# Moving gathered-row picks from the up steps of a mixture layer to the place beside its gate batches

## The chip, the cores and the metric

The kernel runs on the 8 cores of one Trainium2 chip. Each core has five engines with queues of their own: TensorE (PE in the rows; PEld is its weight load), VectorE (DVE), ScalarE (ACT), GpSimd (POOL) and SyncE (SP), which here only issues DMAs. Every core does the whole layer for its own 512 tokens, with no traffic between cores. The metric is the device time of the slowest core, in microseconds (us).

## The reference

Two product-key mixture layers (`ffn`) stand around one state-space branch, each with a residual. The mixtures have 4096 experts; a token takes 8 per head and 4 heads.

```python
q1, q2 = split((x @ Wq).reshape(b, t, H, 2, DK))            # H=4, DK=64
s1, i1 = top_k(einsum(q1, keys[:, :, 0]), 8); s2, i2 = top_k(einsum(q2, keys[:, :, 1]), 8)
final_scores, pk = top_k((s1[..., None] + s2[..., None, :]).reshape(b, t, H, 64), 8)
idx = (i1 * 128 + i2)[pk]
hidden = silu(einsum('btd,bthkd->bthk', x, e_down[idx])) * relu(final_scores)
ffn = einsum('bthk,bthkd->btd', hidden, e_up[idx])

x = x + 0.5 * ffn(layernorm(x)); x = x + branch(layernorm(x)); x = x + 0.5 * ffn(layernorm(x))
```

## The kernel before

The two mixtures are stages s = 0 and 1; between them stands the branch. A core holds 4 token tiles of 128 tokens, and treats them in two ways.

**Tiles 1 to 3** are computed densely over the 32 blocks of 128 experts. 32 *down* steps (`down`, step i) multiply a block's down weights with the tokens: 12 matmuls of 384 columns, because each fp32 operand is split into a rounded high part and a low remainder (high x high, high x low, low x high). ScalarE applies silu (`silu`). 32 *up* steps (`up`, step u) multiply the hidden values with the block's up weights: 9 matmuls of 512 columns. The last TAIL = 2 up steps stand at the end, token tile by token tile. Both kinds of weights pass through a ring of NW = 6 slots: SP loads two items into one of two `raw` buffers, ScalarE rounds them (`weights_high`), and GpSimd or VectorE makes the remainder (`weights_low`). GpSimd does it for the down steps of stage 0 up to item 33, VectorE for the up steps; in stage 1 the down weights' remainders come back from memory.

Which experts a token picked becomes a gate per token and expert. That is done in 12 *batches* of 8 tokens per lane group, at the down steps `GATES_AT` = 8, 9, 11, 13, 15, 16, 18, 20, 22, 23, 25, 27. For batch n VectorE compares (`one_hots`: eq, gated1, hot2), ScalarE expands gated1 into hot1 (`place_values`, four copies), TensorE multiplies hot2 with hot1 (`gates`, 8 small products into O), ScalarE copies the gates of blocks not yet computed into hid (`gates_copy`), and VectorE multiplies those already computed (`gates_mult`). one-hots and gates have two buffers each, so VectorE is one batch ahead of TensorE. Blocks that come between are multiplied with their gate by GpSimd or, from step 23, VectorE (`gate`).

**Tile 0** is computed by *picks*: 33 rows per token, each a gathered row of the table (down and up weights of one expert, 4 KB per token), of which pick 0 is one fixed row. GpSimd gathers a row (`gather`, an indirect DMA into one of NROW = 5 buffers, which must have been freed by the `add` of the pick five before), VectorE takes the product with x and its sum (`project`), ScalarE does silu and the weight (`pick_hidden`, two short activations), VectorE adds the weighted up row to the sum (`add`). For the first EARLY_PICKS = 4 picks, x and the sum lie in SBUF (xs0, acc); after the last gate batch they lie in PSUM (xs_p, acc_p), whose banks the gates and iota used until then.

Every engine runs its instructions in the order in which they are written here; the semaphores alone tie them together. 4 picks stand beside the gate batches 8 to 11, 4 in the last four down steps (AHEAD = 4, steps 28 to 31), and 25 in up steps 0 to 24, one in each. On VectorE a gate batch is comparisons n, multiply n - 1, add n - 9, project n - 8:

```python
one_hots(s, *divmod(n, NB))
if n:
    gates_mult(s, *divmod(n - 1, NB))
if n > EARLY:
    add(s, n - EARLY - 1)
if n >= EARLY:
    project(s, n - EARLY)
```

## Time and profile before

| | us |
|---|---|
| three runs | 420.55, 422.28, 428.78 (median 422.28) |
| profiled execution | 420.32 |
| its span on the slowest core (core 5) | 418.8 |
| spans of the eight cores | 413.9 to 418.8 |
| busy, of the span | PE 91%, PEld 81%, DVE 80%, ACT 54%, POOL 56% |

A busy time is the time in which an engine had an instruction in hand; a share of it over the whole span mixes stages with different limits. Times inside the trace are counted from the first instruction of core 5. In stage 0 the first gate multiply starts at 54.8 us, the up steps at 134.1, the branch at 212.5; in stage 1 the first gate multiply starts at 267.7 and the up steps at 341.0.

### The profile page before, as it was taken

To read this page: it belongs to the slowest core of one execution; us is meant where nothing else is said; L and a number is where in the kernel's file an instruction comes from. 1 tells how busy PE (TensorE), PEld (TensorE's weight loads), DVE (VectorE), ACT (ScalarE), POOL (GpSimd) and SP (SyncE) were. 2 spreads that over 40 slices of the span, in tenths; PEclk is the share of its full clock that TensorE was granted. 3 is DMA by queue.
4 is the path that set the end of the run, shared out by engine and by line. 5 is a ranking of instruction groups with operands and counts; after the bars stand their busy time and mean duration, and the time that the engine had idled before them with its cause. 6 is when DMAs were issued, how large, how long until landed. Compare 5 with 4: busy or idle time off the path is not lost.

```text
span 418.8 us, 8569 instructions; the slowest of 8 cores (413.9 to 418.8 us)
## 1 busy us (share of the span) xinstructions
PE 381.8 (91%) x2173; PEld 340.7 (81%) x2173; DVE 336.4 (80%) x843; ACT 227.7 (54%) x573; POOL 232.8 (56%) x242
## 2 busy tenths in 40 slices
PE   6798998989979899998989989999999999989886
PEld 6798988999979676776766989999999887767765
DVE  3679997865469999999866689977654798999995
ACT  2323567685746566566432314777776565655651
POOL 2676654996866788988411100105141358888962
PEclk9898999999999999999989999999999999999999
DMA  6605881865436445556540223737553532644542
GB/s 175 169 1 173 247 280 40 261 212 177 129 116 179 146 152 160 168 179 185 165 147 0 82 72 109 258 100 236 175 161 112 190 116 78 183 129 126 162 138 100
DMA packets 30064, 62.67 MB, mean 150 GB/s; under 512 B 9682, under 2 KB 10322, under 8 KB 30016
## 3 DMA queue, kind: packets, MB, share of 16 engines
q1 hardware_dynamic: 20512, 54.05, 40.9%
q0 software_dynamic: 9504, 8.08, 7.3%
q8 instruction: 18, 0.29, 0.3%
q14 instruction: 30, 0.25, 0.2%
HBM read 79.21 MB, written 9.44 MB: 212 GB/s over the span
## 4 chain that ended last, share of the span: by engine, by line
PE 40%; DVE 23%; issue 17%; ACT 8%; DMA 5%; POOL 5%; DVEq 1%; ACTq 0%; POOLq 0%; SPq 0%
PE B L1008 22%; PE O L1008 6%; PE O L1056 6%; DVE w L885 4%; DVE B L855 4%; DMA rows<-experts,idx 4%; DVE rows L839 4%; ACT w L510 3%; ACT hot L548 2%; PE O L1143 1%; DVE i L722 1%; DVE hid L862 1%; DMA raw<-weights 1%; PE O L1121 1%; DVE v L713 1%
## 5 line engine op out<-in xcount | busy, mean ns | idle before, releaser
L1008 PE MATMUL O<-w,hs 128*128 128x512 f32 x576 | 137.6, 394 | 11.3 <-DVE hs L868 8.0
L1008 PE MATMUL B<-xT,w 128*128 128x384 f32 x768 | 140.5, 339 | 0.0
L1008 PEld LDWEIGHTS O<-w,hs 128*128 128x128 f32 x576 | 106.0, 188 | 41.6 <-issue 20.3
L1008 PEld LDWEIGHTS B<-xT,w 128*128 128x128 f32 x768 | 133.2, 189 | 0.0
L411 POOL DMA_INDIRECT rows<-experts,idx x64 | 77.9, 1217 | 58.9 <-DVE s L749 37.5
L510 ACT CAST w<-raw 128x512 fp32r<-128x512 f32 x128 | 78.5, 618 | 18.9 <-DMA raw<-weights 18.3
L390 POOL TENSOR_TENSOR w<-raw,w 128x512 fp32r<-128x512 f32 x36 | 47.1, 1318 | 41.2 <-ACT w L510 40.9
L397 POOL TENSOR_TENSOR hs<-hid,hs 128x384 fp32r<-128x384 f32 x56 | 58.6, 1051 | 10.5 <-ACT hs L587 9.5
L885 DVE TENSOR_TENSOR w<-raw,w 128x512 fp32r<-128x512 f32 x60 | 62.6, 1043 | 1.2 <-ACT w L510 1.2
L1056 PE MATMUL O<-hot 128*128 128x128 f32 x384 | 47.4, 277 | 8.8 <-ACT hot L548 8.8
L1056 PEld LDWEIGHTS O<-hot 128*128 128x128 f32 x384 | 45.5, 192 | 11.5 <-issue 11.4
L548 ACT COPY hot<-gated 32x256 f32<-32x256 f32 x96 | 38.7, 403 | 23.3 <-DVE gated L821 22.5
L877 DVE TENSOR_TENSOR hid<-hid,O 128x288 f32<-128x288 f32 (+2 forms) x24 | 16.5, 686 | 35.5 <-ACT hid L538 21.8
L855 DVE SCALAR_TENSOR_TENSOR B<-rows,hval,B 128x512 f32<-128x512 f32 x56 | 41.6, 743 | 1.7 <-ACT hval L558 1.7
L555 ACT ACTIVATE hval<-hval 128x1 f32<-128x1 f32 x66 | 13.4, 203 | 50.2 <-DVE rows L839 50.2
L839 DVE SCALAR_TENSOR_TENSOR rows<-rows,O 128x512 f32<-128x512 f32 x58 | 39.1, 674 | 0.2 <-DMA rows<-experts,idx 0.2
L448 POOL TENSOR_TENSOR hid<-hid,tmp 128x128 f32<-128x128 f32 (+1 forms) x28 | 17.4, 640 | 32.3 <-ACT hid L538 29.3
L587 ACT CAST hs<-hid 128x384 fp32r<-128x384 f32 x64 | 32.0, 503 | 0.1
L1008 PE MATMUL B<-xT,wq 128*128 128x256 f32 x192 | 25.8, 296 | 5.2 <-DVE xT L691 5.2
L1008 PEld LDWEIGHTS B<-xT,wq 128*128 128x128 f32 x192 | 24.9, 203 | 6.6 <-issue 6.6
L826 DVE TENSOR_TENSOR hot<-B,pick 128x1024 f32<-128x1024 f32 x24 | 29.0, 1206 | 0.0
L566 ACT ACTIVATE tmp<-B 128x384 f32<-128x384 f32 (+2 forms) x46 | 18.0, 392 | 19.9 <-PE B L1008 11.4
(100 smaller groups left out, 373.1 us busy)
## 6 DMA issues: line engine op xcount, KB each, us to landing
raw<-weights SPq DMA_DIRECT2D x64, 512.0 KB, 4.0
lows<-w SPq DMA_DIRECT2D x16, 512.0 KB, 5.2
w<-lows SPq DMA_DIRECT2D x16, 512.0 KB, 5.1
xres<-x SPq DMA_DIRECT2D x4, 256.0 KB, 6.0
hid<-query_weights SPq DMA_DIRECT2D x2, 512.0 KB, 8.5
rows<-last_expert POOLq DMA_DIRECT2D x2, 512.0 KB, 3.9
rows<-experts,idx POOLq DMA_INDIRECT x64, 4.2
y<-xres SPq DMA_DIRECT2D x4, 256.0 KB, 2.0
```

Of the source, the lines that this page charges most:

```text
L390: pool.tensor_tensor(slot[:, L, :], raw[:, n // 2 % NR, n % 2, :], slot[:, H, :].bitcast(F32), ALU.subtract).then_inc(split_pool, 1)
L397: pool.tensor_tensor(slot[:, L, :], hid[:, u, :], slot[:, H, :].bitcast(F32), ALU.subtract).then_inc(hid_low_pool, 1)
L411: pool.indirect_dma_start(slot, None, experts_d, bass.IndirectOffsetOnAxis(ap=idx[:, k - 1:k], axis=0), bounds_check=last_expert, oob_is_e ...
L510: act.copy(w[:, n % NW, H, :], raw[:, p % NR, n % 2, :]).then_inc(w_high, 1)
L548: ins = act.copy(hot1[rows_of, n % 2, q, :, :], gated1[rows_of, n % 2, :, :])
L587: act.copy(hs[:, u % NH, H, :], hid[:, u, :]).then_inc(hid_high, 1)
L826: dve.tensor_tensor(hot2[:, n % 2, :, :], iota_p.unsqueeze(1).to_broadcast([P, GB, P]), picks[:, 1, :].unsqueeze(2).to_broadcast([P, GB, P ...
L839: dve.scalar_tensor_tensor(out=down_row, in0=down_row, scalar=1.0, in1=xs_row, op0=ALU.mult, op1=ALU.mult, accum_out=hval[:, 0, k:k + 1]). ...
L855: dve.scalar_tensor_tensor(out=sum_out, in0=up_row, scalar=hval[:, 2, k:k + 1], in1=sum_in, op0=ALU.mult, op1=ALU.add).then_inc(added, 1)
L885: dve.tensor_tensor(slot[:, L, :], raw[:, n // 2 % NR, n % 2, :], slot[:, H, :].bitcast(F32), ALU.subtract).then_inc(split_dve, 1)
L1008: ins = pe.matmul(out, lhs(a), rhs(b), start=first and k == 0, stop=last and k == 2)
L1056: ins = pe.matmul(out[:, g, :], hot2[:, n % 2, g, :], hot1[:, n % 2, :, g, :], start=True, stop=True)
```

## The change

The picks before the up steps are given by a table, PICKS_IN, one number per gate batch and stage: in stage 0 one pick in each of the batches 4 to 7 and two in each of 8 to 11 (12), in stage 1 one in each of 3 to 7 and two in each of 8 to 11 (13). With the 4 of the last down steps that leaves 17 and 16 picks for the up steps; they are spread over 29 steps (pick j of them at step j x 29 // 17 or 16). On VectorE the adds and projects of a batch now stand between the comparisons of the next batch and the multiply with this one's gates; on ScalarE a pick's activations stand between `place_values` and `gates_copy`. `gather_step` gives each gather a place in GpSimd's order: one step after the gate batch (or step) in which the pick that used its buffer is projected.

```diff
-EARLY = 8
-EARLY_PICKS = BATCHES - EARLY
-DOWN_PICKS = EARLY_PICKS + AHEAD
-GATHER_AT = GATES_AT[2]
+PICKS_IN = ((0, 0, 0, 0, 1, 1, 1, 1, 2, 2, 2, 2), (0, 0, 0, 1, 1, 1, 1, 1, 2, 2, 2, 2))
+EARLY_PICKS = [sum(batches) for batches in PICKS_IN]
+DOWN_PICKS = [picks + AHEAD for picks in EARLY_PICKS]
+UP_SPAN = 29
...
+def picks_by_turn(s):
+    left = PICKS - DOWN_PICKS[s]
+    counts = list(PICKS_IN[s]) + [1] * AHEAD
+    counts += [sum(j * UP_SPAN // left == u for j in range(left)) for u in range(STEPS)]
+    firsts = [sum(counts[:turn]) for turn in range(len(counts))]
+    return [list(range(first, first + count)) for first, count in zip(firsts, counts)]
...
+def turn_step(turn):
+    return GATES_AT[turn] if turn < BATCHES else AHEAD_AT + turn - BATCHES
+
+def gather_step(s, k):
     if k < NROW:
-        return GATHER_AT + k
-    if k - NROW + 1 < EARLY_PICKS:
-        return GATES_AT[k - NROW + 1 + EARLY] + 1
-    return AHEAD_AT + 1 + k - NROW - (EARLY_PICKS - 1)
+        first = next(turn for turn, picks in enumerate(TURNS[s]) if picks)
+        return GATES_AT[first - 3] + 1 + k
+    turn = next(turn for turn, picks in enumerate(TURNS[s]) if k - NROW in picks)
+    return turn_step(turn if turn < BATCHES - 1 else turn + 1) + 1
...
 
-                        if (n := t * NB + b) > EARLY:
-                            pick_hidden(s, n - EARLY - 1)
                         if t * NB + b + 1 < BATCHES:
                             place_values(s, t * NB + b + 1)
+                        for k in picks_in(s, t * NB + b):
+                            pick_hidden(s, k)
                         gates_copy(s, t, b)
...
 
                     one_hots(s, *divmod(n, NB))
+                    for k in picks_in(s, n - 1):
+                        add(s, k)
+                    for k in picks_in(s, n):
+                        project(s, k)
                     if n:
                         gates_mult(s, *divmod(n - 1, NB))
-                    if n > EARLY:
-                        add(s, n - EARLY - 1)
-                    if n >= EARLY:
-                        project(s, n - EARLY)
...
 
-                    if DOWN_PICKS + u < PICKS:
-                        project(s, DOWN_PICKS + u)
+                    for k in picks_in(s, BATCHES + AHEAD + u):
+                        project(s, k)
                     if u + NW < STEPS:
                         weights_low(s * ITEMS + STEPS + NW + u)
-                    if 0 < u <= PICKS - DOWN_PICKS:
-                        add(s, DOWN_PICKS + u - 1)
+                    for k in picks_in(s, BATCHES + AHEAD + u - 1) if u else []:
+                        add(s, k)
```

VectorE in stage 0, the comparisons of batch 10 and what follows, with the semaphores that each instruction waits for. B, gated and hot are the comparisons, hid<-hid,O is the multiply with gates, acc the add, rows,hval the project. Before:

```order
L815 TENSOR_TENSOR B<-B,pick 128x256 [waits value_done]
L821 TENSOR_TENSOR gated<-B,pick 128x256 [waits eq_done,placed]
L826 TENSOR_TENSOR hot<-B,pick 128x1024 [waits g_mm]
L877 TENSOR_TENSOR hid<-hid,O 128x23x4x8 [waits silu_done,g_copy]
L855 SCALAR_TENSOR_TENSOR acc<-rows,hval,acc 128x512 [waits weighted,added]
L839 SCALAR_TENSOR_TENSOR rows,hval<-rows,xs 128x512 [waits gathered2]
```

The same place now:

```order
L837 TENSOR_TENSOR B<-B,pick 128x256 [waits value_done]
L843 TENSOR_TENSOR gated<-B,pick 128x256 [waits eq_done,placed]
L848 TENSOR_TENSOR hot<-B,pick 128x1024 [waits g_mm]
L877 SCALAR_TENSOR_TENSOR acc<-rows,hval,acc 128x512 [waits weighted,added] x2
L861 SCALAR_TENSOR_TENSOR rows,hval<-rows,xs 128x512 [waits gathered3]
L861 SCALAR_TENSOR_TENSOR rows,hval<-rows,xs 128x512 [waits gathered4]
L899 TENSOR_TENSOR hid<-hid,O 128x23x4x8 [waits silu_done,g_copy]
```

Two adds (picks 6 and 7) and two projects (picks 8 and 9, the latter in row buffer 4) stand ahead of the multiply with batch 9's gates, where one add and one project stood behind it.

ScalarE in stage 0, batch 9 (down step 23). hot<-gated is the expansion for batch 10, the two hval rows are a pick, hid<-O is the gates' copy, tmp<-B the silu of step 23, w<-raw the rounding of item 29. Before:

```order
L555 ACTIVATE hval<-hval 128x1 [waits projected]
L558 ACTIVATE hval<-hval,share 128x1 [waits merge_c,pick_silu]
L548 COPY hot<-gated 32x256 [waits value_done,g_mm]
L548 COPY hot<-gated 32x256 x3
L538 COPY hid<-O 128x9x4x8 [waits g_mm]
L566 ACTIVATE tmp<-B 128x384 [waits used,gate_pool]
L510 CAST w<-raw 128x512 [waits raw_in0,used]
```

The same place now:

```order
L569 COPY hot<-gated 32x256 [waits value_done,g_mm]
L569 COPY hot<-gated 32x256 x3
L576 ACTIVATE hval<-hval 128x1 [waits projected]
L579 ACTIVATE hval<-hval,share 128x1 [waits merge_c,pick_silu]
L576 ACTIVATE hval<-hval 128x1 [waits projected]
L579 ACTIVATE hval<-hval,share 128x1 [waits merge_c,pick_silu]
L559 COPY hid<-O 128x9x4x8 [waits g_mm]
L587 ACTIVATE tmp<-B 128x384 [waits used,gate_pool]
L531 CAST w<-raw 128x512 [waits raw_in0,used]
```

The pick that stood ahead of the expansion is gone from there, and two stand between the expansion and the copy.

GpSimd in stage 0, down steps 21 to 24. w<-raw,w is the remainder of item i + 6 (it waits for ScalarE's rounding of it), hid<-hid,tmp the gate multiply of step i - 1, rows<-experts a gather, fw the branch's matrix. Before:

```order
L390 TENSOR_TENSOR w<-raw,w 128x512
L448 TENSOR_TENSOR hid<-hid,tmp 128x256
L425 TENSOR_SCALAR fw<-fw,fac 64x32 x4
L428 TENSOR_TENSOR fw<-fw 64x64
L390 TENSOR_TENSOR w<-raw,w 128x512
L448 TENSOR_TENSOR hid<-hid,tmp 128x256
L390 TENSOR_TENSOR w<-raw,w 128x512
L448 TENSOR_TENSOR hid<-hid,tmp 128x256
L390 TENSOR_TENSOR w<-raw,w 128x512
L411 DMA rows<-experts,idx 128x1024
```

The same place now:

```order
L411 TENSOR_TENSOR w<-raw,w 128x512
L469 TENSOR_TENSOR hid<-hid,tmp 128x256
L432 DMA rows<-experts,idx 128x1024
L446 TENSOR_SCALAR fw<-fw,fac 64x32 x4
L449 TENSOR_TENSOR fw<-fw 64x64
L411 TENSOR_TENSOR w<-raw,w 128x512
L469 TENSOR_TENSOR hid<-hid,tmp 128x256
L411 TENSOR_TENSOR w<-raw,w 128x512
L469 TENSOR_TENSOR hid<-hid,tmp 128x256
L432 DMA rows<-experts,idx 128x1024 x2
L411 TENSOR_TENSOR w<-raw,w 128x512
L432 DMA rows<-experts,idx 128x1024 x2
```

Here the gather of pick 8 stands in step 21, those of picks 9 and 10 at the end of step 23, behind that step's remainder and gate multiply, and those of 11 and 12 in step 24, where one gather (pick 5) stood.

## Rows read from the trace of the kernel before

**Rows 1.** Busy time by stretch, up phase of stage 0; then clock, DMA share, GB/s.

```profile
146.00:205.00 59.00, 55.31 (x234) 42.60 (x234) 58.15 (x103) 37.24 (x104) 49.94 (x43) 1.00 0.53 162
```

**Rows 2.** VectorE's timeline, stage 0, the adds of two up steps: start, duration, instruction.

```profile
157.33 0.74 DVE L855 SCALAR_TENSOR_TENSOR B<-rows,hval,B 128x512 f32<-128x512 f32 x1
...
159.83 0.74 DVE L855 SCALAR_TENSOR_TENSOR B<-rows,hval,B 128x512 f32<-128x512 f32 x1
```

**Rows 3.** TensorE's timeline, up phases of both stages; in brackets the idle time before.

```profile
140.01 4.67 PE L1008 MATMUL O<-w,hs 128*128 128x512 f32 x18 [1.23 <-POOL hs L397]
...
176.39 1.07 PE L1106 MATMUL B<-M,fw 64*64 64x512 f32 x2
...
196.83 11.17 PE L1008 MATMUL O<-w,hs 128*128 128x512 f32 x48 [1.25 <-DVE hs L868]
...
346.45 12.82 PE L1008 MATMUL O<-w,hs 128*128 128x512 f32 x54 [1.19 <-POOL hs L397]
...
403.06 12.50 PE L1008 MATMUL O<-w,hs 128*128 128x512 f32 x54 [1.25 <-DVE hs L868]
```

**Rows 4.** TensorE's timeline, stage 0: the gate multiplies of batches 5, 9, 10, 11.

```profile
84.82 2.02 PE L1056 MATMUL O<-hot 128*128 128x128 f32 x16 [1.74 <-ACT hot L548]
...
107.27 2.02 PE L1056 MATMUL O<-hot 128*128 128x128 f32 x16 [0.50 <-ACT hot L548]
...
113.31 1.95 PE L1056 MATMUL O<-hot 128*128 128x128 f32 x16
...
121.87 2.02 PE L1056 MATMUL O<-hot 128*128 128x128 f32 x16 [2.44 <-ACT hot L548]
```

**Rows 5.** Groups by shape, VectorE's adds and projects: busy us, mean ns of one.

```profile
L855 DVE SCALAR_TENSOR_TENSOR B<-rows,hval,B 128x512 f32<-128x512 f32 x56 | 41.6, 743 | 1.7 <-ACT hval L558 1.7
L839 DVE SCALAR_TENSOR_TENSOR rows<-rows,O 128x512 f32<-128x512 f32 x58 | 39.1, 674 | 0.2 <-DMA rows<-experts,idx 0.2
...
L839 DVE SCALAR_TENSOR_TENSOR rows<-rows,xs 128x512 f32<-128x512 f32 x8 | 6.6, 824 | 0.0
L855 DVE SCALAR_TENSOR_TENSOR acc<-rows,hval,acc 128x512 f32<-128x512 f32 x6 | 6.4, 1068 | 6.3 <-ACT hval L558 6.3
```

**Rows 6.** Timeline of all engines at the join of the stages.

```profile
209.57 1.14 ACT L510 CAST w<-raw 128x512 fp32r<-128x512 f32 x2 [4.62 <-DMA raw<-weights]
...
212.50 1.86 PE L1121 MATMUL O<-hid 128*64 128x128 f32 x8 [2.02 <-ACT hid L641]
```

**Rows 7.** ScalarE's timeline, stage 0: expansions of batches 10 and 11, a pick between.

```profile
111.33 1.66 ACT L548 COPY hot<-gated 32x256 f32<-32x256 f32 x4 [2.29 <-DVE gated L821]
...
115.24 0.20 ACT L555 ACTIVATE hval<-hval 128x1 f32<-128x1 f32 x1
...
119.97 1.65 ACT L548 COPY hot<-gated 32x256 f32<-32x256 f32 x4 [4.14 <-DVE gated L821]
```

**Rows 8.** VectorE's timeline, stage 0, batch 10: multiply with gates, add, project.

```profile
113.51 0.92 DVE L877 TENSOR_TENSOR hid<-hid,O 128x736 f32<-128x736 f32 x1 [1.19 <-ACT hid L538]
116.02 1.16 DVE L855 SCALAR_TENSOR_TENSOR acc<-rows,hval,acc 128x512 f32<-128x512 f32 x1 [1.59 <-ACT hval L558]
117.10 1.78 DVE L839 SCALAR_TENSOR_TENSOR rows<-rows,xs 128x512 f32<-128x512 f32 x1
```

**Rows 9.** GpSimd's timeline, stage 0: a gather of step 12, the gate multiply of step 23.

```profile
76.87 1.09 POOL L411 DMA_INDIRECT rows<-experts,idx  x1 [0.18 <-issue]
...
115.90 0.72 POOL L448 TENSOR_TENSOR hid<-hid,tmp 128x256 f32<-128x256 f32 x1
```

**Rows 10.** Groups of the page: the second activation of a pick, mean ns.

```profile
L558 ACT ACTIVATE hval<-hval,share 128x1 f32<-128x1 f32 x66 | 19.5, 296 | 6.4 <-ACT hval L555 0.4
```

**Rows 11.** DMA issues of the page: count, KB each, median us from issue to landing.

```profile
raw<-weights SPq DMA_DIRECT2D x64, 512.0 KB, 4.0
...
rows<-experts,idx POOLq DMA_INDIRECT x64, 4.2
```

**Rows 12.** Busy time by stretch, branch of stage 0; the granted clock follows POOL.

```profile
212.60:216.00 3.40, 3.40 (x16) 3.07 (x17) 2.28 (x6) 0.26 (x1) 1.10 (x2) 0.50 0.72 257
```

More of the change, by code:

```diff
@@ L68, in hidden_beside, with picks_in @@
     return [v for v in range(AHEAD if u == 0 else u + LEAD, u + LEAD + 1) if v < STEPS]
-def gather_step(k):
+def picks_by_turn(s):
+    left = PICKS - DOWN_PICKS[s]
+    counts = list(PICKS_IN[s]) + [1] * AHEAD
+    counts += [sum(j * UP_SPAN // left == u for j in range(left)) for u in range(STEPS)]
+    assert sum(counts) == PICKS
+    firsts = [sum(counts[:turn]) for turn in range(len(counts))]
+    return [list(range(first, first + count)) for first, count in zip(firsts, counts)]
+TURNS = [picks_by_turn(s) for s in range(STAGES)]
+def picks_in(s, turn):
+    return TURNS[s][turn] if turn >= 0 else []
+def turn_step(turn):
+    return GATES_AT[turn] if turn < BATCHES else AHEAD_AT + turn - BATCHES
+def gather_step(s, k):
     if k < NROW:
-        return GATHER_AT + k
-    if k - NROW + 1 < EARLY_PICKS:
-        return GATES_AT[k - NROW + 1 + EARLY] + 1
-    return AHEAD_AT + 1 + k - NROW - (EARLY_PICKS - 1)
+        first = next(turn for turn, picks in enumerate(TURNS[s]) if picks)
+        return GATES_AT[first - 3] + 1 + k
+    turn = next(turn for turn, picks in enumerate(TURNS[s]) if k - NROW in picks)
+    return turn_step(turn if turn < BATCHES - 1 else turn + 1) + 1
 def gated_first(i):
@@ L437, in gathers @@
                 for k in range(PICKS):
-                    if gather_step(k) == step:
+                    if gather_step(s, k) == step:
                         gather(s, k)
@@ L632, in _ @@
                         weights_high(n)
[L633 to L634 removed]
+                    for k in picks_in(s, BATCHES + AHEAD + u):
+                        pick_hidden(s, k)
                 if s + 1 == STAGES:
@@ L948, in _ @@
                     weights_low(s * ITEMS + AHEAD_AT + NW + k)
-                    add(s, EARLY_PICKS + k - 1)
-                    project(s, EARLY_PICKS + k)
-                add(s, DOWN_PICKS - 1)
+                    for j in picks_in(s, BATCHES + k - 1):
+                        add(s, j)
+                    project(s, EARLY_PICKS[s] + k)
+                add(s, DOWN_PICKS[s] - 1)
                 gate(s, STEPS - 1)
```

18 lines of the change are left out of this document (9 added, 9 removed).

## The prediction

> **What bounds the kernel now.** I read the busy time by stretch first, then the rows of single engines in the two up phases and the two stretches of gate batches, then the join between the stages. In the up phase VectorE is busy 58.15 of 59.00 us [rows 1]: it, and not TensorE, sets the pace. One up step of VectorE (one pick's add and project and one weight remainder) repeats every 2.50 us, from 157.33 to 159.83 [rows 2]. TensorE alone needs 12.50 us for 54 matmuls, which is 6 steps of 2.083 us: the last row of [rows 3] is such a run without a wait. So every up step loses 0.2 to 0.4 us to VectorE. In stage 0 the 28 steps from 140.01 to the 36th matmul of the row at 196.83 (the last 12 of its 48 belong to the tails: 196.83 + 11.17 x 36 / 48 = 205.2) take 65.2 us; in stage 1 the 30 steps from 346.45 to 403.06 + 12.50 = 415.56 take 69.1 us [rows 3].
>
> Beside the gates TensorE is nearly full, but it does wait: 1.74, 0.50 and 2.44 us ahead of the gate multiplies of batches 5, 9 and 11 of stage 0 [rows 4], each time for ScalarE's expansion of the first one-hots (tile hot). That expansion waits for VectorE's comparisons of the same batch and, through ScalarE's silu, in stage 0 also for GpSimd's gate multiplies.
>
> **What the change takes out of the up phase.** 8 picks of 25 leave stage 0's up steps and 9 of 25 leave stage 1's. A pick costs VectorE 0.743 + 0.674 = 1.42 us there [rows 5], so 2.50 - 1.42 = 1.1 us is left for a step without one. 17 picks over 30 steps make (17 x 2.50 + 13 x 1.1) / 30 = 1.9 us a step, below TensorE's 2.083: TensorE becomes the bound. Stage 0's 28 steps then take 28 x 2.083 = 58.3, plus the products of the state matrix, which VectorE's pace hid and TensorE's does not (1.07 us for the last two [rows 3], some 1.4 with the two before): 59.7 instead of 65.2, 5.5 saved. Stage 1's 30 take 62.5 instead of 69.1: 6.6 saved. I take 1.0 and 0.8 off these: k = 0 of the last four down steps now holds two adds, which moves the second gather of step 29 and the hidden remainder behind it by about half a microsecond, and steps 0 and 1 both hold a pick (5.0 us of VectorE against 4.2 of TensorE) before any slack has been built. So **-4.5 and -5.8** (bounds -5.5 to -3.5, -6.6 to -4.6).
>
> **The join of the stages.** ScalarE sat idle 4.62 us for the first pair of the next stage's weights, and TensorE then waited 2.02 us for ScalarE [rows 6]. That load is issued behind VectorE's last weight remainder, which was the last thing a late VectorE did. With VectorE no longer late the load starts some five microseconds sooner, and the wait goes: **-2.0** (bounds -2.5 to -0.5).
>
> **What stands beside the gates.** In the new order VectorE does comparisons n+1, the adds of turn n, the projects of turn n+1, then the multiply with batch n's gates. ScalarE does the two activations of a pick between expansion n+1 and the copy of gates n. How long is one turn, from one expansion to the next? In the old rows it runs from 111.33 to 119.97, 8.64 us, but 115.24 - 112.99 of that (112.99 is 111.33 + 1.66, the four copies) is the delay until ScalarE came to the pick, which it now takes at once: 8.64 - 2.25 = 6.4 us with one pick [rows 7]. In that turn both of the pick's VectorE instructions were slow, 1.16 and 1.78 us [rows 8]; at the up phase's 0.743 and 0.674 it is about 4.9. The next pick adds 1.42, or 1.07 + 0.82 = 1.9 at the means beside the gates [rows 5]. So a turn of one pick takes 4.9 to 6.4 us and one of two 6.3 to 8.5, where TensorE goes from one gate multiply to the next in 6.04 when nothing holds it (107.27 to 113.31) [rows 4]. One pick fits, two do not.
>
> Why the means differ: the sum and x lie in SBUF beside the gates (1068 and 824 ns) and in PSUM in the up phase (743 and 674 ns) [rows 5]. The Trainium skill (SBUF — State Buffer, Who interferes with whom) says that a VectorE instruction with two SBUF inputs contends with a GpSimd instruction that reads SBUF. By that rule each of the four instructions of a two-pick turn could be held, which would put every turn at the upper bound of 8.5 and the sum near (c) below. The rows agree that there is contention; the sum goes by their means.
>
> Stage 0, batch by batch:
> - Batch 5. GpSimd's queue now has one more gather (1.09 us, and 0.18 before it [rows 9]) ahead of the four gate multiplies of step 13, which release ScalarE's silu, its expansion and so the wait of 1.74 at 84.82 [rows 4]: **+1.2**.
> - Batches 6 to 9. Three turns of one pick eat the slack; ScalarE then comes late to step 20, where the silu of step 21 waits for GpSimd's multiply of step 16 in any case, and the expansion of batch 9 follows it. **+2** (0 if the turns are short, 3.6 if each is 6.4).
> - Batch 10. A turn of two picks, 7.8, against 6.04: **+1.8** (0.8 to 2.4).
> - Batch 11, the largest term. Pick 9 is projected in this turn and needs the row buffer of pick 4. Its gather stands in GpSimd's queue at step 23, behind the weight remainder and the gate multiply of that step, and the weight remainder waits for ScalarE's rounding of step 23, which comes after the whole of ScalarE's batch 9. In the old rows it takes 115.90 + 0.72 - 111.33 = 5.3 us from the start of the expansion to the end of that gate multiply [rows 7, 9]. Two picks on ScalarE add 2 x (0.20 + 0.30) = 1.0 [rows 7, 10], the gather lands 4.2 us after its issue [rows 11] and has 0.18 before it: the project starts 10.7 us after the expansion of batch 10 began, some 6 later than VectorE is ready for it. Behind it on VectorE stand the multiply with batch 9's gates and the comparisons of batch 11, for which ScalarE and then TensorE wait. Then 0.7 for the project, 0.9 for the multiply with batch 9's gates [rows 8], 1.1 for the comparisons up to the expansion (117.10 + 1.78 = 118.88 to 119.97), and 1.9 from there to TensorE (119.97 to 121.87) [rows 4, 7, 8]: 15.3 us after the expansion. Batch 10's own gate multiply begins 2.0 after it (113.31 - 111.33), so the distance is 13.3 us instead of 8.56: **+4.7**. Without this wait the distance would be that of a turn, 7.8.
> - TensorE may come back from a long wait at the lower clock: after the wait at 212.50 the granted clock was 0.50, the lower level of 1.2 GHz, for 3.40 us [rows 12], so 1.7 us of work lost. It isn't certain here: **+0.8** (0 to 1.7).
>
> Sum for the gates of stage 0: +10.5 (6.7 to 13.6). In stage 1 GpSimd does no weight remainder before step 26, so the gathers go out as soon as their buffer is free, and the project of a turn finds its row landed. What is left are the turns of two picks, which a slack of one expansion nearly covers: **+0.8** (0 to 3).
>
> **The sum.** -4.5 - 5.8 - 2.0 + 10.5 + 0.8 = -1.0 us on the profiled execution, 420.32 us (span 418.8 and 1.5 around it): 419.3. The runs shown have a median of 422.28, the two lower ones lie at 420.55 and 422.28, 0.2 and 2 us above the profiled one. So I say **420 us**. All bounds on one side would give 412 and 428.
>
> **Rivals.** (a) *The gather is no wait.* If pick 9's row has landed when VectorE comes to it, because ScalarE reaches its rounding of step 23 earlier than I put it, batch 11 follows batch 10 after about 7 us and even the old 2.44 of waiting shrinks: 5.5 us less than with the wait (13.3 - 7.8), 0.8 less for the clock, which is 413, and with short turns 3 less again, 410; I take 412. For it: the other gathers of the stage all land in time by the same count, so one step's shift would do. Against: the order of the queue is fixed, and each link has its row. (b) *The up steps do not get shorter*, and the kernel is slower. The two raw buffers form a loop: load (4.0 us [rows 11]), two roundings on ScalarE, two remainders on VectorE, next load into the same buffer. TensorE's pace leaves it 4 x 2.083 = 8.33 us; in the old pace it had 4 x 2.40. My count of the loop is 4.0 + 1.4 + 0.6 + 1.3 with up to 1.4 of a pick between, 7.3 to 8.7. It decides from 8.33 on; only if it stayed near 9.6 would the whole 10.3 us of gain be lost: 430. (c) *The turns are longer than the rows say*, every add and project beside the gates slowed as the worst were (1.78 and 1.16): then both stages end at their upper bounds, +13.6 and +3, and the sum is 425.
>
> **How the numbers follow.** About 2% is what a measurement of this kernel can tell from no change: 8.4 us. I give the forecast 0.62, (a) 0.18, (b) 0.08, (c) 0.12. The range takes the forecast with its bounds, most of (a) and (c): **412 to 427**. Faster by over 2% needs (a) with short turns, or the forecast with every bound on the good side: 0.15; slower by over 2% needs (b) or the end of (c), 0.10; within 2%, 0.75.
>
> **What the new profile would show.** Right: up steps of 12.5 to 12.8 us for 54 matmuls with VectorE under 95% busy; no wait of 2 us at the first product of the branch; a VectorE wait of some 6 us for rows<-experts in the last batches of stage 0 with TensorE idle 5 to 8 us ahead of batch 11's gate multiply there, and none in stage 1. The step on batch 11 is wrong if that wait is absent; the step on the up phase is wrong if 54 matmuls still take over 14 us; the price of the turns is wrong if stage 1's gate multiplies stretch too. A core that falls to the lower clock elsewhere would move the total by 1.7 us either way.

## The result, and the profile after

The changed kernel is slower: 450.0 us median (449.12 to 454.43, 4 runs) against 424.91 for the kernel before (420.55 to 428.78), a ratio of 1.072 with a 95% interval of 1.057 to 1.087. 420 was forecast, with 427 as the upper end. One thing is needed to read these numbers: in the runs on this chip a core's mean granted clock was 0.845 to 0.984, with 0.81 over long stretches, while on another chip the same program had means of 0.957 and more, but for two cores of one run (0.912 and 0.922), and took 440 us, 1.044 [1.039, 1.049] of the kernel before. Those 440 are what the steps below explain.

From the profile page of the changed kernel (its slowest core), then windows of its up phases on two cores (busy us of PE, PEld, DVE, ACT, POOL; granted clock, DMA share, GB/s):

```profile
span 452.8 us, 8569 instructions; the slowest of 8 cores (443.8 to 452.8 us)
...
PE 419.8 (93%) x2173; PEld 382.2 (84%) x2173; DVE 346.1 (76%) x843; ACT 226.4 (50%) x573; POOL 230.7 (51%) x242
```

```profile
162.00:221.00 59.00, 59.00 (x222) 47.53 (x222) 48.96 (x80) 33.38 (x87) 39.29 (x36) 0.81 0.48 152
```

```profile
370.00:400.00 30.00, 27.61 (x117) 21.57 (x117) 24.69 (x43) 15.56 (x42) 22.20 (x22) 1.00 0.39 121
```

And of the kernel before, a window of stage 1's up phase on its slowest core, which was not shown above:

```profile
346.45:376.40 29.95, 27.74 (x117) 21.53 (x118) 28.41 (x53) 17.97 (x51) 26.07 (x23) 1.00 0.44 134
```

VectorE fell from 58.15 of 59 us [rows 1] to 48.96: the picks did leave the up phase. But on core 2 TensorE fills all of it at 0.81 and does 222 multiplies where it did 234. On core 7, in stage 1 and at full clock, it does 117 in 30.00 us where the kernel before did 117 in 29.95: VectorE is busy 24.69 us instead of 28.41, and that bought nothing there.

The gate multiplies of batches 5, 9, 10 and 11 of stage 0 on core 2, which answer to [rows 4]:

```profile
85.05 2.78 PE L1079 MATMUL O<-hot 128*128 128x128 f32 x16 [3.11 <-ACT hot L569]
...
114.80 3.75 PE L1079 MATMUL O<-hot 128*128 128x128 f32 x16 [6.20 <-ACT hot L569]
123.41 1.95 PE L1079 MATMUL O<-hot 128*128 128x128 f32 x16
137.71 3.46 PE L1079 MATMUL O<-hot 128*128 128x128 f32 x16 [8.19 <-ACT hot L569]
```

The wait of 8.19 ahead of batch 11 is the one forecast (5 to 8). The one of 6.20 ahead of batch 9 is not. Timeline of VectorE and GpSimd ahead of each, same core (start, duration, instruction, idle time before it):

```profile
103.70 0.68 DVE L861 SCALAR_TENSOR_TENSOR rows<-rows,xs 128x512 f32<-128x512 f32 x1
...
104.31 6.91 DVE L861 SCALAR_TENSOR_TENSOR rows<-rows,xs 128x512 f32<-128x512 f32 x1
104.74 1.28 POOL L411 TENSOR_TENSOR w<-raw,w 128x512 fp32r<-128x512 f32 x1
105.97 2.80 POOL L469 TENSOR_TENSOR hid<-hid,tmp 128x256 f32<-128x256 f32 x4
...
108.73 1.25 POOL L411 TENSOR_TENSOR w<-raw,w 128x512 fp32r<-128x512 f32 x1
109.95 0.71 POOL L469 TENSOR_TENSOR hid<-hid,tmp 128x256 f32<-128x256 f32 x1
...
133.20 0.69 DVE L861 SCALAR_TENSOR_TENSOR rows<-rows,xs 128x512 f32<-128x512 f32 x1 [7.35 <-DMA rows<-experts,idx]
```

These are two different losses. At 133.20 VectorE sat idle 7.35 us for the row of pick 9: that is the late gather of the forecast. At 104.31 it was *busy*, by the record, for 6.91 us with a project that takes 0.68: the second project of the first two-pick turn. Over those 6.91 us GpSimd ran seven instructions, from 104.74 to 110.66 (109.95 + 0.71), without a gap, and the project ended 0.56 us after them. The old 1.78 us of [rows 8] is the same thing in small: that project ended at 118.88, 0.55 us after the one GpSimd instruction that it had met.

```profile
116.59 1.74 POOL L390 TENSOR_TENSOR w<-raw,w 128x512 fp32r<-128x512 f32 x1
```

In the groups of the profile page, which answer to [rows 5], a mean hides it:

```profile
L861 DVE SCALAR_TENSOR_TENSOR rows<-rows,xs 128x512 f32<-128x512 f32 x25 | 26.8, 1094 | 9.9 <-DMA rows<-experts,idx 7.3
...
L877 DVE SCALAR_TENSOR_TENSOR acc<-rows,hval,acc 128x512 f32<-128x512 f32 x23 | 17.6, 765 | 19.5 <-ACT hval L579 18.6
```

A third loss came with these waits: TensorE came back from them at half clock. On the second chip the stretch from the first gate multiply of stage 0 to its up steps holds 20.5 us at a granted clock of 0.50 (the lower level, 1.2 GHz) on a mean core, where the kernel before has 3.0; TensorE was busy for 12.7 us of that, and 2.9 before. Two windows of core 5 there, behind the long project and behind the late row:

```profile
115.70:122.40 6.70, 3.74 (x17) 3.77 (x18) 4.96 (x8) 3.74 (x12) 3.44 (x7) 0.50 0.45 158
136.20:146.30 10.10, 4.64 (x20) 4.67 (x21) 7.41 (x13) 5.11 (x16) 3.68 (x4) 0.50 0.13 36
```

It shows in the rows above too: 16 gate multiplies behind the two waits take 3.75 and 3.46 us, and 1.95 at 123.41. Half of the busy time, 6.4 us instead of 1.5, is the work so lost: up to 4.9 us more than before, an estimate, which lies inside the distances between the batches below.

Where the time goes, stage by stage. The numbers are the times between the starts of TensorE's gate multiplies, of its first up multiply and of its first branch product, as means over the eight cores, in us; the up phase of stage 1 runs to the end of its last up multiply. "change" is the changed kernel on the second chip; the other columns are experiments, told below.

```
                        before change early_rows all_three thin_up order_alone six_nine_again
st. 0 batches 0 to 4      24.3   24.1       24.9      24.0    24.3        24.9           24.7
      batches 4 to 6      12.3   15.4       13.8      15.3    10.9        10.9           11.0
      batches 6 to 8      11.9   12.1       12.4      12.4    11.9        11.9           11.9
      batch 8 to 9         4.5   10.1        9.2       7.4     6.7         6.4            7.1
      batch 9 to 10        6.0    8.3        8.2       8.2     7.4         7.3            7.4
      batch 10 to 11       8.5   14.8        8.1       8.8     6.0         6.0            6.0
      batch 11 to up      13.3   14.4       13.1      13.5    12.2        12.2           12.6
      up phase, to branch 77.0   74.2       76.3      73.4    73.8        76.4           75.1
branch, to st. 1 batch 0  53.8   54.0       54.0      54.1    54.0        53.9           54.2
st. 1 batches 0 to 8      43.5   43.5       43.5      43.7    43.5        43.5           43.7
      batch 8 to up       29.9   33.0       33.2      34.1    28.0        28.0           29.7
      up phase            74.4   72.7       73.2      70.4    68.4        73.1           69.9
span                     416.3  434.1      426.6     422.7   404.2       411.4          411.8
```

### The profile page after: what moved, and what is told of

It is laid out like the page before. It is cut to its first block, busy times and chain, and to the rows that moved or that the text cites. A ratio compares the mean times of both kernels' runs of the same rounds, so it can differ in the third digit from the quotient of the medians.

```text
span 452.8 us, 8569 instructions; the slowest of 8 cores (443.8 to 452.8 us)
## 1 busy us (share of the span) xinstructions
PE 419.8 (93%) x2173; PEld 382.2 (84%) x2173; DVE 346.1 (76%) x843; ACT 226.4 (50%) x573; POOL 230.7 (51%) x242
## 4 chain that ended last, share of the span: by engine, by line
PE 71%; DVE 11%; issue 7%; ACT 4%; DMA 3%; POOL 2%; SPq 1%; DVEq 0%; ACTq 0%; POOLq 0%
PE O L1031 35%; PE B L1031 25%; PE O L1079 7%; DVE rows L861 3%; ACT hot L569 2%; DMA xres<-x 2%; DVE i L744 1%; DMA rows<-experts,idx 1%; PE O L1144 1%; POOL w L411 1%; DVE v L735 1%; DVE hid L899 1%; PE B L1152 1%; PE B L1157 1%; DVE xT L713 1%
## 5 line engine op out<-in xcount | busy, mean ns | idle before, releaser
L1031 PE MATMUL O<-w,hs 128*128 128x512 f32 x576 | 153.0, 434 | 0.1
L1031 PE MATMUL B<-xT,w 128*128 128x384 f32 x768 | 152.4, 360 | 0.0
L1031 PEld LDWEIGHTS O<-w,hs 128*128 128x128 f32 x576 | 125.0, 218 | 26.8 <-issue 1.9
L1031 PEld LDWEIGHTS B<-xT,w 128*128 128x128 f32 x768 | 145.0, 208 | 0.0
L432 POOL DMA_INDIRECT rows<-experts,idx x64 | 73.2, 1144 | 82.2 <-DVE s L771 39.1
L1079 PE MATMUL O<-hot 128*128 128x128 f32 x384 | 55.6, 307 | 19.3 <-ACT hot L569 19.3
L1079 PEld LDWEIGHTS O<-hot 128*128 128x128 f32 x384 | 53.8, 220 | 21.3 <-issue 21.3
L576 ACT ACTIVATE hval<-hval 128x1 f32<-128x1 f32 x66 | 13.3, 201 | 50.2 <-DVE rows L861 49.8
L861 DVE SCALAR_TENSOR_TENSOR rows<-rows,xs 128x512 f32<-128x512 f32 x25 | 26.8, 1094 | 9.9 <-DMA rows<-experts,idx 7.3
L877 DVE SCALAR_TENSOR_TENSOR B<-rows,hval,B 128x512 f32<-128x512 f32 x39 | 29.1, 746 | 6.1 <-ACT hval L579 6.1
L877 DVE SCALAR_TENSOR_TENSOR acc<-rows,hval,acc 128x512 f32<-128x512 f32 x23 | 17.6, 765 | 19.5 <-ACT hval L579 18.6
```

The costliest lines, as they stand in the source:

```text
L432: pool.indirect_dma_start(slot, None, experts_d, bass.IndirectOffsetOnAxis(ap=idx[:, k - 1:k], axis=0), bounds_check=last_expert, oob_is_e ...
L861: dve.scalar_tensor_tensor(out=down_row, in0=down_row, scalar=1.0, in1=xs_row, op0=ALU.mult, op1=ALU.mult, accum_out=hval[:, 0, k:k + 1]). ...
L877: dve.scalar_tensor_tensor(out=sum_out, in0=up_row, scalar=hval[:, 2, k:k + 1], in1=sum_in, op0=ALU.mult, op1=ALU.add).then_inc(added, 1)
L1031: ins = pe.matmul(out, lhs(a), rhs(b), start=first and k == 0, stop=last and k == 2)
L1079: ins = pe.matmul(out[:, g, :], hot2[:, n % 2, g, :], hot1[:, n % 2, :, g, :], start=True, stop=True)
```

## The experiments

**The change, and its parts.** First the same program again, on another chip:

> The changed kernel once more, nothing edited. Theory C (the granted clock): in the profile of the changed kernel most cores ran at a granted clock of 0.81 from the start of the first up phase; if the changed kernel itself brings that on, most runs are again 440 to 455 us with core means of 0.85 to 0.91, while the kernel before, run beside it, keeps means of 0.97 or more in most runs. Rival N (the clock is the chip's own affair and met the two kernels by chance): the changed kernel's cores lie at 0.97 or more in most runs and its median is 427 to 432. Theory H (VectorE held up by GpSimd, and the late gather): in either case the least disturbed cores stay above 426, since they took 427 to 430 in the runs shown.

Measured: 440.19 us (439.44 to 441.37), 1.044 [1.039, 1.049]; core means of the clock 0.963 to 0.983 in the profiled execution, and 1.00 in windows of both up phases on its core 5. So theory C falls: the changed kernel alone does not bring the lower clock. Rival N's 427 to 432 was too low, though: without the 0.81, 17.8 us of span are still lost. Then the up phase of the change, with the gates as thin as before; the last 8 picks of each stage are left out:

```
-PICKS = 1 + HK
+PICKS = 1 + HK - 8
+PICKS_IN = ((0, 0, 0, 0, 0, 0, 0, 0, 1, 1, 1, 1), (0, 0, 0, 0, 0, 0, 0, 0, 1, 1, 1, 1))
```

> Leaves out the last 8 of the 33 picks of each stage; the other 25 stand as in the kernel before beside the gates (one in each of batches 8 to 11) and over 29 up steps, so VectorE does in the up phase what it does after the change, and the gate batches carry no more than before. By the prediction's own step on the up phase: 4.5 and 5.8 less in the up phases, 2 less at the join, so 408. Theory H (weight remainders on VectorE are held by GpSimd's hidden remainders, so the up steps get only about 2 us a stage shorter): 414 to 417 at full clock. Theory C (an up phase that TensorE paces brings the granted clock down to 0.81): the up phases take 75 us or more on the cores that fall, and the run 425 to 440, with no gate batch any longer than before.

Measured: 408.48 us, 0.969 [0.964, 0.974], core means 0.982 to 0.996. That the total is the 408 of the expectation is partly chance: of the 12.1 us of span, 9.2 come from the up phases (3.2 and 6.0, where 6.5 with the join and 5.8 were counted) and 3.4 from stage 0's gate batches, which lost their waits. But TensorE's pace is the one counted, 54 multiplies in 12.5 us, at full clock:

```profile
330.40 23.32 PE L1031 MATMUL O<-w,hs 128*128 128x512 f32 x99
354.10 6.39 PE L1031 MATMUL O<-w,hs 128*128 128x512 f32 x27 [0.37 <-POOL hs L418]
361.12 24.86 PE L1031 MATMUL O<-w,hs 128*128 128x512 f32 x108 [0.64 <-DVE hs L890]
386.29 12.51 PE L1031 MATMUL O<-w,hs 128*128 128x512 f32 x54 [0.31 <-DVE hs L890]
```

But stage 1's part of the gain is 6.0 (74.4 to 68.4), in the changed kernel only 1.8 (72.7), though it has 16 picks in those steps and this one 17. The two stages apart, by the table PICKS_IN alone:

> Stage 0 has the picks of before (one in each of batches 8 to 11, 25 in its up steps), stage 1 those of the change. Theory H: the 6.91 us project and the 7 us wait for the row of pick 9 are gone, stage 0's gate batches are within 2 us of before, and the run is 416 to 420 at full clock. Theory C: stage 0 stays at a granted clock of 0.98 or more until the second up phase, which falls to 0.81 on several cores: 420 to 428. Rival N: the clock falls in stage 0 on as many cores as in the changed kernel.

> Stage 0 has the picks of the change, stage 1 those of before. Theory H: stage 0's gate batches are 14 to 17 us longer than before, as in the changed kernel, and its up phase some 2 shorter at full clock: 430 to 434. Theory C: the first up phase falls to 0.81 on most cores and stays there into stage 1: 440 to 450. By the prediction's own sizes for stage 0 (-4.5, -2, +10.5) it would be 424.

Measured: 424.6 (1.005 [1.002, 1.008]) with the change in stage 1 alone (its stage 0 has the new order too, and its 25 picks over 29 up steps), 436.32 (1.033 [1.027, 1.039]) with it in stage 0 alone. Both lie above theory H's ranges, and with core means of the clock of 0.970 to 0.996 and 0.956 to 0.978 in their profiles they are not theory C's either. So most of the loss is stage 0's; with the change in stage 0 alone the project of 6.9 us was there on 7 of 8 cores; stage 1, which was to gain 5 net, gains nothing: from batch 8 to the end it takes 106.7 us on a mean core, 104.3 before.

**The long project.** In the changed kernel, in "again" and in the three others with the same two-pick turn and no other edit near it (stage1_as_before, early_rows, late_first_rows), it stood at 6.9 us on 31 of 40 cores and at 0.7 on 9; batches 8 and 9 are 10.0 to 12.6 us apart on the former and 4.5 to 6.4 on the latter. Core 0 of "again" is one of the nine:

```profile
104.09 0.69 DVE L861 SCALAR_TENSOR_TENSOR rows<-rows,xs 128x512 f32<-128x512 f32 x1
104.57 1.35 POOL L411 TENSOR_TENSOR w<-raw,w 128x512 fp32r<-128x512 f32 x1
```

On five of the nine, GpSimd's remainder starts 0.48 to 0.75 us after the project instead of 0.43; on the other four it starts at 0.43 too, but takes 1.38 to 1.40 us instead of 1.28, so there it is GpSimd that waits. Less than a tenth of a microsecond decides between 0.7 and 6.9. Two edits on GpSimd, a fill and a wait, tell what ends the hold:

```
             def weights_low(n):
+                pool.memset(gap[:, next_gap, :], 0.0)
...          (the same ahead of every gate multiply and hidden remainder)
```

> The changed kernel with a fill of 3 numbers a partition put on GpSimd ahead of every weight remainder, gate multiply and hidden remainder of the steps, an instruction that writes SBUF and reads none of it. Theory H (a VectorE instruction with both inputs in SBUF is held as long as GpSimd's reads of SBUF follow each other without a break): the project of 6.9 us falls to 2 or less, the weight remainders of 2.3 and 3.15 us in the up phases to 1.5 or less; the distance from batch 8 to 9 of stage 0 falls from 10.1 to 6.5 or less, stage 1's up phase from 72.7 to 70 or less, and the run from 440 to about 432. Rival (the 6.9 us are a wait for the row, or for something else than the port, which the record puts inside the instruction): the project stays at 6.9 us and the run at 440, or above it by what some 170 fills cost GpSimd.

Measured: 440.46 us, and the project at 7.18 on five of eight cores. GpSimd went through the fills as through the rest:

```profile
105.15 7.18 DVE L873 SCALAR_TENSOR_TENSOR rows<-rows,xs 128x512 f32<-128x512 f32 x1
105.55 0.12 POOL L410 MEMSET gap<- 128x3 f32 x1
105.62 1.29 POOL L421 TENSOR_TENSOR w<-raw,w 128x512 fp32r<-128x512 f32 x1
106.82 0.12 POOL L410 MEMSET gap<- 128x3 f32 x1
106.88 0.75 POOL L481 TENSOR_TENSOR hid<-hid,tmp 128x256 f32<-128x256 f32 x1
```

The theory as I had put it fell: a break in the reads is not enough. The project even grew by about what the fills added, and it again ended 0.55 us (at 112.33) after GpSimd's last instruction ahead of a pause (111.78). Next, waits instead of fills, on top of the early gathers that are told below:

```
             def weights_low(n):
+                pool.wait_ge(*last)     # the end of GpSimd's own previous remainder or multiply
...          (the same ahead of every gate multiply and hidden remainder)
```

> The kernel early_rows with a wait added on GpSimd ahead of every weight remainder, gate multiply and hidden remainder, for the end of GpSimd's own previous one: the same instructions, but with a pause between each two. Theory H in its narrower form (the project is held until GpSimd stops issuing; a fill without a pause did not free it): the 6.9 us project falls to 2.5 or less on every core, the distance from batch 8 to 9 from 9.2 to 6.5 or less, and the run from 433 to 428 to 430. Rival (it is held until GpSimd runs out of reads that it already has in its queue, whether or not it pauses between them, or it is not GpSimd at all): still 6.9 us or more on most cores, run at 433 to 436.

Measured: no project over 2.29 us on any core (2.26 to 2.29 on four, about 0.7 on the others). Batches 8 and 9 are 5.65 apart in the mean of all cores, but six of these ran at a mean clock of 0.91; on the two at full clock they are 7.3 and 7.4 apart, where early_rows, without the waits, has 10.0 to 11.5 on its held cores. So the forecast of 6.5 or less was missed. The total, 438.51, cannot be set beside the others for that clock; the two cores at full clock had spans of 421.1 and 422.5. On one of them:

```profile
106.61 2.29 DVE L881 SCALAR_TENSOR_TENSOR rows<-rows,xs 128x512 f32<-128x512 f32 x1
107.04 1.30 POOL L426 TENSOR_TENSOR w<-raw,w 128x512 fp32r<-128x512 f32 x1
108.61 0.89 POOL L488 TENSOR_TENSOR hid<-hid,tmp 128x256 f32<-128x256 f32 x1 [0.27 <-POOL w L426]
```

The project gets in at the first pause, 0.27 us long, and ends at 108.90, 0.56 us after the remainder; GpSimd's next multiply now takes 0.89 us instead of 0.73. That shows the hold: GpSimd keeps VectorE out until it pauses. In the change itself the pause that ended it was the 0.16 to 0.17 us that stand ahead of a gather.

**The late row.**

```
+    if s == 0 and k in (9, 10):
+        return GATES_AT[8]          # step 22 instead of 23
```

> The changed kernel with the gathers of picks 9 and 10 of stage 0 moved from step 23 to the end of step 22 of GpSimd's queue, ahead of the weight remainder and the gate multiply of step 23. Theory G (the row of pick 9 is late because its gather stands behind that remainder): VectorE's wait of about 7 us for the row is gone, the distance from batch 10 to 11 falls from 14.75 to 8 or 9, and the run from 440 to 434. Rival (VectorE and ScalarE have two picks to do in that turn, and the wait only covers it): the distance stays above 12 and the run at 438 or more.

Measured: 432.9 us, beside 440.46 for gaps on the same chip; batches 10 and 11 are 8.1 apart instead of 14.8, and VectorE's wait for the row is gone. The mechanism in the prediction stands. Its price was somewhat higher than put there: 6.7 us, where rival (a) had 5.5 (13.3 - 7.8).

> Both edits together. Theories H and G add: 426 to 428. If one hides the other: 431 or more.

Measured: 434.79 (1.027 [1.018, 1.035]), about as early_rows alone, where 426 to 428 was the theory: the fills add nothing, as in "gaps".

**What is left.**

```
+    if s == 0 and k < NROW:
+        return (11, 13, 14, 15, 16)[k]
```

> The changed kernel with the gathers of picks 0 to 4 of stage 0 at steps 11, 13, 14, 15 and 16 instead of 10 to 14, so one of them instead of three stands on GpSimd ahead of the four gate multiplies of step 13. Theory (the gathers delay the gate multiplies and by them ScalarE and the expansion of batch 5): batches 4 to 8 take 25 to 26 us instead of 27.6, the run 438. Rival (VectorE's projects and adds beside batches 4 to 7, and the holds of its merge instructions, cost it): 27 us or more, the run 440 or, where a row now comes late, 442.

Measured: 441.14, and batches 4 to 6 take 15.4 us, as before the edit: the number is the rival's, and its second half, a row that now comes late, is what the trace shows. ScalarE's silu ahead of the expansion of batch 5, which waits for GpSimd's gate multiplies of step 13, on core 5 of the kernel before, of "again" and of order_alone (an experiment below whose gathers stand behind step 13):

```profile
81.98 0.28 ACT L566 ACTIVATE tmp<-B 128x128 f32<-128x128 f32 x1 [3.45 <-POOL hid L448]
```

```profile
83.28 0.28 ACT L587 ACTIVATE tmp<-B 128x128 f32<-128x128 f32 x1 [4.51 <-POOL hid L469]
```

```profile
82.40 0.28 ACT L587 ACTIVATE tmp<-B 128x128 f32<-128x128 f32 x1 [2.44 <-POOL hid L469]
```

On a mean core the first of these multiplies ends 3.0 us after TensorE's gate multiplies of batch 4 have begun in the kernel before, with two gathers ahead of it, 4.1 us in the change, with three, and 1.9 in order_alone, with none. In late_first_rows, with one, it is 1.3: the gathers do delay the multiplies, and the edit took that away. (One gather comes out below none, so once most of them are away something else sets the time. What that is stays open.) The edit brought another wait: the row of pick 0, gathered a step later, landed late. On core 5, ScalarE and VectorE:

```profile
77.51 0.28 ACT L589 ACTIVATE tmp<-B 128x128 f32<-128x128 f32 x1 [1.99 <-POOL hid L471]
79.89 1.65 ACT L571 COPY hot<-gated 32x256 f32<-32x256 f32 x4 [1.33 <-DVE gated L845]
```

```profile
77.75 0.69 DVE L863 SCALAR_TENSOR_TENSOR rows<-rows,xs 128x512 f32<-128x512 f32 x1 [4.40 <-DMA rows<-last_expert]
```

VectorE's first project waits 4.2 to 6.2 us for that row on the eight cores (1.3 to 3.7 in the change), the comparisons of batch 5 stand behind it, and the expansion now waits for these. One wait was exchanged for the other.

> The changed kernel, 12 and 13 picks, with the pauses on GpSimd, the early gathers of picks 9 and 10, and the late gathers of picks 0 to 4. Theory (hold, late row and gathers are the loss): stage 0's gates come to 84 to 86 us from the first batch to the first up matmul (82 before, 100 in the changed kernel), the up phases to 73 and 70, and the run at full clock to 421 to 424. Rival (turns of two picks cost more than these three): 427 or more.

Measured: 427.52 (426.8 to 428.95), 1.015 [1.011, 1.019]. The up phases came out as expected (73.4 and 70.4), the total did not. Beside late_first_rows on the same chip the pauses and the early gathers are worth 13.6 us. The rest is still above the kernel before. Batches 4 to 6 (+3.0) have the late row of pick 0 as above (3.9 to 6.3 us). Batches 8 to 10 take 15.6 us, 5.1 more than before; 13.7 of that are there with single picks too (order_alone). Stage 1 from batch 8 to the up steps takes 34.1, 4.2 more than before and 6.1 more than order_alone: there the turns of two picks do not fit, with or without a hold. Inside them VectorE's share and ScalarE's were not separated.

**Fewer picks.** Only the table PICKS_IN and UP_SPAN (by stage) are edited here.

> The changed kernel with one pick in each of batches 4 to 11 in both stages, 8 beside the gates and 21 over 29 up steps. Theory H and G: no turn of two picks, so no second project to be held and no project that needs a row before its gather can go; batches 9 to 11 of both stages are within 2 us of before, up phases 2 to 4 us shorter each: 416 to 420. Rival (picks beside the gates cost whatever their number in a turn, by GpSimd's gathers ahead of its gate multiplies): batches 4 to 8 of stage 0 stay 3 us longer than before and stage 0 loses more than it gains: 422 to 428.

Measured: 420.97, 0.999 [0.996, 1.002], between the theory and the rival: the picks beside batches 4 and 5 of stage 0, and the gathers for them, cost what the up phase gives. Batches 4 to 6 take 15.2 us against 12.3, and ScalarE waits 4.1 to 5.5 us for GpSimd's multiplies there.

> Only the order of VectorE and ScalarE of the change: as many picks beside the gates as before (one in each of batches 8 to 11) and the other 25 over 25 up steps as before. From thin_up and stage1_as_before: the gate batches 9 to 11 of stage 1 take 5.95 us each instead of 6.5 and 7.1 and stage 0 loses the waits of batches 5 and 11, so the gates are 1.5 and 2 us shorter, the up phases within 1 us of before: 416 to 418. Rival (what the gates give back is lost in an up phase in which VectorE is the bound): 420 to 422.

> One pick in each of batches 6 to 11 of stage 0 (23 over 25 up steps) and 3 to 11 of stage 1 (20 over 29). Theory H and G (single picks cost nothing as long as GpSimd's gathers do not stand ahead of its gate multiplies of step 13): stage 0's gates within 1 us of before, up phase 1 to 2 shorter; stage 1's gates 1 shorter, up phase 4 shorter: 413 to 415. Rival (a single pick beside batches 6 and 7 costs stage 0 some 2.5 us a batch as in one_a_batch): 417 to 420.

> One pick in each of batches 8 to 11 of stage 0 (25 over 25 up steps) and 3 to 11 of stage 1 (20 over 29). Stage 0 as in order_alone, stage 1 with gates 1 to 2 shorter and an up phase of 70 to 71 instead of 74.4: 413 to 415. Rival (stage 1's up phase stays at 72.7 or more, as in the changed kernel, whatever the turns): 416 to 418.

Measured, in one set: 415.61 (415.06 to 417.29), 418.18 (412.76 to 441.4) and 415.43 (414.67 to 418.35); the kernel before had 421.55 to 442.44 beside them, too scattered for a ratio. The three runs of six_and_nine in which no core's mean clock was under 0.97 took 412.76 to 413.36, as forecast; order_alone came out just under its forecast, and four_and_nine just above. So order_alone is a gain, but it holds two things: the new order of VectorE and ScalarE, and the places of the gathers that go with it (stage 0's first five stand in steps 17 to 21 instead of 11 to 15). Batches 4 to 6 give 1.4 of it (12.3 to 10.9); no pick stands there in either kernel, and only the gathers differ; in stage 1 TensorE goes from batch 8 to the up phase in 28.0 us instead of 29.9.

> The kernel six_and_nine (one pick in each of batches 6 to 11 of stage 0 and 3 to 11 of stage 1) with the pauses on GpSimd. Theory H: what holds are left there (2.05 us at a project, 1.95 at weight remainders) go, so 411 to 413. Rival (the pauses cost GpSimd more than the holds cost VectorE, since GpSimd's gate multiplies release ScalarE in stage 0): 414 to 417.

> The kernel six_and_nine once more, nothing edited, for its ratio: 413 on a chip at full clock, 0.98 of the kernel before.

Measured: 421.16 with the pauses, 0.999 [0.996, 1.002], and 416.4 (414.35 to 438.36) without, 0.984 [0.980, 0.988]. The theory (411 to 413) and the rival (414 to 417) both missed the total with the pauses. With one pick in a turn there is little left to free; that the waits delay GpSimd's own gate multiplies is argued from the distance of batches 8 and 9 (9.3 us, 7.1 without), not shown. The kernel of 6 and 9 single picks is faster than the kernel before by 1.6% (1.2 to 2.0).

## Why the prediction was wrong

Three steps failed: the price of batches 6 to 9, the gain of stage 1's up phase, and the join. By its own steps, with the table's "change" against "before" (sum predicted -1.0, measured +17.8 in the mean span):

- **Up phases.** Stage 0's 30 steps up to the tail: -4.5 predicted, -3.8 measured (70.3 to 66.5), within the bounds. Stage 1's: -5.8 predicted, -1.8 measured (74.4 to 72.7, before rounding). The count of TensorE's pace was right (thin_up). What failed in stage 1 is the sentence that VectorE's 1.9 us a step lies below TensorE's 2.083: a mean, with VectorE's instructions taken at their lengths of before. The mean length of its weight remainders hardly moved (1.06 us, 1.03 before), but on every core one of stage 1's now takes over 3 us, where none took over 1.50. It meets GpSimd's remainders of hidden rows. Core 5 of "again", stage 1:

```profile
401.15 3.15 DVE L907 TENSOR_TENSOR w<-raw,w 128x512 fp32r<-128x512 f32 x1 [0.30 <-ACT w L531]
401.74 1.99 POOL L418 TENSOR_TENSOR hs<-hid,hs 128x384 fp32r<-128x384 f32 x2
...
408.54 0.70 DVE L890 TENSOR_TENSOR hs<-hid,hs 128x384 fp32r<-128x384 f32 x1
...
409.39 0.93 PE L1031 MATMUL O<-w,hs 128*128 128x512 f32 x3 [2.01 <-DVE hs L890]
```

  A remainder of 0.68 takes 3.15, and TensorE waits 2.01 for what stands behind it. With pauses (all_three) stage 1's up phase is 70.4. The rest, to 68.4, lies in its first six steps: they take 14.5 us in the change and 14.1 with the pauses, but 12.6 in thin_up, one_a_batch and order_alone, which have no turn of two picks. In those three VectorE begins the first weight remainder of the phase 4.8 to 5.0 us ahead of the first up multiply, in the change 2.4. So VectorE's late start goes with the two-pick turns; no run moved it alone.
- **The join**, -2.0 predicted. The stretch from the tail to the branch grew instead by 1.0 (6.7 to 7.7). The wait for ScalarE [rows 6] did go, and another took its place: picks spread to up step 27 make VectorE late with the normalised x.

```profile
228.36 1.09 PE L1135 MATMUL B<-ident,xs 128*128 128x128 f32 x4 [2.74 <-DVE xs L708]
```

  25 picks over 29 up steps (stage0_as_before) took 79.8 us to the branch, over 25 steps (order_alone) 76.4.
- **Batch 5**, +1.2 predicted, +1.4 measured, with the cause as put: one more gather stands ahead of GpSimd's multiplies, which end 1.1 us later, and ScalarE waits for them. What it did not count is that VectorE also waits for the row of pick 0 here:

```profile
79.47 0.69 DVE L861 SCALAR_TENSOR_TENSOR rows<-rows,xs 128x512 f32<-128x512 f32 x1 [3.00 <-DMA rows<-last_expert]
```

- **Batches 6 to 9**, +2 (0 to 3.6) predicted, +7.5 measured, 1.7 of it at batch 6 and 5.6 between 8 and 9: the step that failed most. It counted turns of one pick, though VectorE has both projects of batch 8 and an add ahead of batch 9; and the longest project that it counted with was the 1.78 us of the old trace [rows 8], as the upper bound of what GpSimd can do to VectorE. That row had met one GpSimd instruction; this one meets seven, and took 6.91. Rival (c) named the longer turns, and priced them by the same row, at 425.
- **Batch 10**, +1.8 predicted, +2.3 measured.
- **Batch 11**, +4.7 predicted, +6.2 measured, with the cause as put: the row's wait 7.35 us, the distance 14.75 where 13.3 was counted.
- **Stage 1's gates**, +0.8 (0 to 3) predicted, +3.1 measured: turns of two picks take 7.7 and 7.2 where 5.95 would be TensorE's pace.
- **Clock**, +0.8 (0 to 1.7) predicted for half clock behind one long wait. There were two such waits, and the estimate above is up to 4.9 more than before, inside the distances of batches 9 to 11 and up to the up steps. The 0.81 that the first chip shows beside 450 was not counted, and comes with no rule that these runs show.
- **Not listed**, +1.8: what is left of the 17.8, most of it (1.2) from batch 11 to the up steps.

## What to carry to other kernels

A bound taken from the slowest row of a trace holds only for the neighbours that the row had: before instructions are moved beside another engine's queue, count how many of that queue's instructions follow each other without a wait, since the price is the whole train. Look for groups with two SBUF inputs on VectorE whose longest duration is far above the shortest; busy time of that kind is a wait in disguise, and a list of waits does not show it. A row fetched ahead must go out early enough to land, and yet not stand ahead of what another engine waits for: late_first_rows mended the second and broke the first. And a mean per step below the other engine's pace is a gain only as far as the picks fall where the slack is.

## What the runs showed of the hardware

From batch 6 of stage 0 on, in the changed kernel, the VectorE instructions that were stretched to 1.5 us and more (projects and adds beside the gates, gate multiplies, weight remainders) all had two tensors in SBUF as inputs. The projects of the up phase, whose x lies in PSUM, took at most 0.69 us on any core of the changed kernel, beside GpSimd's hidden remainders and gathers. (In six_and_nine one instruction with a single tensor was stretched too: the first add, a row times a scalar, took 1.77 to 1.94 us on seven of eight cores, where the changed kernel had 0.48 to 0.70.) The Trainium skill (SBUF — State Buffer, Who interferes with whom) says that a VectorE instruction with two SBUF inputs contends with a GpSimd instruction that reads SBUF, not with one that only writes it. The Trainium skill (SBUF — State Buffer, Summary: rules for kernel authors) says that the second of the two to issue is blocked until the first has finished. The trace agrees that they contend and that one of them is held. Which one goes by a tenth of a microsecond: with its record 0.43 us ahead of GpSimd's the project was held on 31 cores and not on four, with 0.48 or more on none of five. The trace differs on how long: 6.91 us across seven GpSimd instructions, 7.18 with fills between them, and 2.29 only where GpSimd paused for 0.27 us.

The granted clock of 0.81 lies between the two levels of 1.2 and 2.4 GHz. In the profile of the change cores 0 and 1 had it from about 7 us to 312 us, while cores 2 and 3 had 1.00, with short stretches of 0.50, up to 146 us. Core 0 and core 2 over the same 20 us (busy us as above; the clock follows POOL):

```profile
40.00:60.00 20.00, 19.93 (x107) 19.62 (x106) 19.57 (x71) 11.73 (x26) 12.55 (x10) 0.81 0.83 245
```

```profile
40.00:60.00 20.00, 19.72 (x125) 19.43 (x124) 19.16 (x75) 12.58 (x27) 12.29 (x11) 1.00 0.87 264
```

